# Attention scores and maximum products split into four 32-column strips each

### What is the reference?

```python
def _L0_xattn_ref(q, k, v):
    qh = q.reshape(B, S, KV, G, D).transpose(0, 2, 3, 1, 4)
    kh = k.reshape(B, S, KV, D).transpose(0, 2, 1, 3)
    vh = v.reshape(B, S, KV, D).transpose(0, 2, 1, 3)
    scores = jnp.einsum('bkgsd,bktd->bkgst', qh, kh) / scale
    weights = jax.nn.softmax(scores, axis=-1)
    out = jnp.einsum('bkgst,bktd->bkgsd', weights, vh)
    return out.transpose(0, 3, 1, 2, 4).reshape(B, S, E)
...
x = x + _L0_xattn_ref(_layernorm(x, axis=-1), ctx_512, ctx_512)
x = x + _L0_ffn_ref(_layernorm(x, axis=-1), ...)
```

### What was edited?

Each product of `score_for_max` and `score` is split along its stationary operand (the 128 output partitions) into four products of 32 output partitions, with the same moving operand. The outputs, their banks and the semaphores are the same; the last of the strips raises the semaphore. The first batch's maximum products (`first_scored`) and the transposes stay as they were.

```diff
+STRIPS = tuple(slice(c, c + 32) for c in range(0, P, 32))
...
                     for j in range(2):
-                        last = nc.tensor.matmul(ps_max[:, pair, j], q_stack[0:ROWS, n % 2, G * k + 2 * pair + j, st * P:(st + 1) * P],
-                                                k_stack[0:ROWS, n % 2, k, :], start=True, stop=True)
+                        for strip in STRIPS:
+                            last = nc.tensor.matmul(ps_max[strip, pair, j], q_stack[0:ROWS, n % 2, G * k + 2 * pair + j, st * P + strip.start:st * P + strip.stop],
+                                                    k_stack[0:ROWS, n % 2, k, :], start=True, stop=True)
                     last.then_inc(max_scored, 1)
...
                 for pair in range(2):
-                    last = nc.tensor.matmul(ps_score[:, tc, 2 * pair:2 * pair + 2, :], k_stack[:, n % 2, k, tc * P:(tc + 1) * P],
-                                            q_stack[:, n % 2, G * k + 2 * pair:G * k + 2 * pair + 2, :], start=True, stop=True)
+                    for strip in STRIPS:
+                        last = nc.tensor.matmul(ps_score[strip, tc, 2 * pair:2 * pair + 2, :], k_stack[:, n % 2, k, tc * P + strip.start:tc * P + strip.stop],
+                                                q_stack[:, n % 2, G * k + 2 * pair:G * k + 2 * pair + 2, :], start=True, stop=True)
                 last.then_inc(scored, 1)
```

### Where does the old version spend its time?

One profiled execution on the slowest core, in us unless ns is written; L12 is line 12 of the kernel. 1 busy time (PEld: TensorE's weight loads), 2 busy tenths in 40 slices (PEclk: granted clock), 3 DMA queues, 4 the chain that ended last, 5 costly groups with the idle time before them and its releaser, 6 DMA issues. The chain is left out here.

```text
span 810.0 us, 15654 instructions
## 1 busy us (share of the span) xinstructions
PE 739.3 (91%) x4924; PEld 563.0 (70%) x4925; DVE 461.9 (57%) x931; ACT 283.6 (35%) x430; POOL 336.9 (42%) x355
## 2 busy tenths in 40 slices
PE   1569899999999887899999999999999999799996
PEld 1223444444444345889999999999999998699996
DVE  6998788888889773753433333333333333255554
ACT  1016667767676752232312222222222222121120
POOL 3345356356464622722563166267071500222221
PEclk9999999999999997999999999999999999899999
DMA  8895566667696402641344487687376521224343
GB/s 308 206 301 150 142 169 199 166 183 214 163 282 168 135 2 97 195 167 78 163 147 150 122 248 222 206 242 229 138 218 202 171 79 40 78 94 127 120 126 104
DMA packets 115478, 132.65 MB, mean 164 GB/s; under 512 B 6032, under 2 KB 88464, under 8 KB 115440
## 3 DMA queue, kind: packets, MB, share of 16 engines
q1 hardware_dynamic: 90000, 72.12, 30.7%
q0 software_dynamic: 25440, 60.04, 24.4%
HBM read 82.85 MB, written 49.02 MB: 163 GB/s over the span
## 5 line engine op out<-in xcount | busy, mean ns | idle before, releaser
L596 DVE TENSOR_REDUCE maxes<-ps_max 128x2 f32<-128x512 f32 x224 | 149.9, 685 | 24.9 <-PE ps_max L868 22.6
L520 ACT ACTIVATE probs<-ps_score 128x1024 f32<-128x1024 f32 x128 | 131.1, 1024 | 73.9 <-PE ps_score L880 72.4
L1441 DVE TENSOR_TENSOR hiddena<-ps_ua,gateda 128x352 f32<-128x352 f32 x55 | 28.9, 525 | 173.8 <-ACT gateda L1398 173.8
L868 PE MATMUL ps_max<-k_stack,q_stack 96*128 96x256 bf16 x448 | 87.7, 278 | 6.6 <-DMA k_stack<-k_scr 3.4
L868 PEld LDWEIGHTS ps_max<-k_stack,q_stack 96*128 96x128 bf16 x448 | 33.9, 98 | 83.1 <-DVE maxes L596 35.1
L1039 POOL TENSOR_TENSOR w_lowa<-stagea,w_higha 128x1408 fp32r<-128x1408 f32 (+2 forms) x32 | 81.3, 2542 | 23.9 <-DMA w_higha<-in_L_ffn_w_gate_dram 23.2
L1398 ACT ACTIVATE gateda<-ps_ga 128x352 f32<-128x352 f32 x55 | 25.5, 463 | 181.8 <-PE ps_ua L1574 181.8
L893 PE MATMUL ps_out<-probs,v_aug 128*32 128x256 f32 x1024 | 81.6, 391 | 7.0 <-ACT out_t L513 7.0
L880 PE MATMUL ps_score<-q_stack,k_stack 98*128 98x512 bf16 x256 | 78.0, 386 | 1.3 <-DVE maxes L601 1.3
L1402 ACT ACTIVATE h_higha<-ps_ha 128x384 fp32r<-128x384 f32 x55 | 27.0, 491 | 101.8 <-PE ps_ha L1583 101.8
L1374 POOL DMA_INDIRECT y_inb<-y_sorted,slots x32 | 30.3, 948 | 74.9 <-DVE resultb L1479 69.5
(11 more groups left out here) (225 smaller groups left out, 1722.7 us busy)
## 6 DMA issues: line engine op xcount, KB each, us to landing
q_stack<-q_scr SPq DMA_DIRECT2D x16, 768.0 KB, 6.0
x_sorted<-zero SPq DMA_DIRECT2D x8, 1280.0 KB, 9.0
x_ina<-x_sorted SPq DMA_DIRECT2D x39, 256.0 KB, 2.7
y_sorted<-to_sorta SPq DMA_DIRECT2D x39, 256.0 KB, 2.1
q_scr<-q_part SPq DMA_DIRECT2D x8, 768.0 KB, 3.6
stagea<-in_L_ffn_w_gate_dram POOLq DMA_DIRECT2D x8, 704.0 KB, 4.8
stagea<-in_L_ffn_w_up_dram POOLq DMA_DIRECT2D x8, 704.0 KB, 5.9
w_higha<-in_L_ffn_w_gate_dram POOLq DMA_DIRECT2D x8, 704.0 KB, 5.7
```

Source lines behind the costliest of these rows:

```text
L520: nc.scalar.activation(probs[:, k % 2, tc], ps_score[:, tc], ACT.Exp, scale=SCALE).then_inc(exp_done, 1)
L596: nc.vector.tensor_reduce(maxes[:, k // HALF, st, h:h + 2], ps_max[:, pair], AX_X, ALU.max).then_inc(max_taken, 1)
L868: last = nc.tensor.matmul(ps_max[:, pair, j], q_stack[0:ROWS, n % 2, G * k + 2 * pair + j, st * P:(st + 1) * P], k_stack[0:ROWS, n % 2, k, ...
L1441: nc.vector.tensor_tensor(hidden[:, 0:HID], ps_u[:, 0:HID], gated[:], ALU.mult).then_inc(hidden_ready, 1)
```

### How fast was the old version?

| what | value |
|---|---|
| time, median of 3 (range) | 812.51 us (810.04 to 813.07) |
| profiled execution, time / span | 811.76 us / 810.0 us |
| TensorE matmul busy | 739.3 us (91%), 4924 instructions |
| TensorE weight load busy | 563.0 us (70%), 4925 instructions |
| VectorE busy | 461.9 us (57%) |
| ScalarE busy | 283.6 us (35%) |
| maximum products, L868 | x448, 87.7 us busy, 278 ns each |
| score products, L880 | x256, 78.0 us busy, 386 ns each |
| weighing products, L893 | x1024, 81.6 us busy, 391 ns each |

### What happened to the run time?

Change in run time: +1.8%.

| | before | changed |
|---|---|---|
| time, median (range) | 811.27 us (808.98 to 813.07), 4 runs | 827.5 us (820.04 to 830.38), 4 runs |
| ratio, 95% interval | | 1.0183 [1.0148, 1.0219] |
| span of the profiled execution | 810.0 us | 824.5 us |
| last weighing of the attention loop ends at | 295.1 us | 310.3 us |

The kernel is slower by 1.8%, where 1.7% faster was forecast. The loss lies in the attention loop: its last weighing ends 15.2 us later, against 14.5 us for the whole span.

The account below looks back on a forecast made before the run. TensorE was taken to bound the attention loop; 2.25 us saved a batch made 18 us at most over eight batches, of which 14 were taken, so 798 us, 8 times in 10 between 786 and 822.

Parts of the forecast that it names:

- TensorE sets the pace in the attention loop: Attention loop: TensorE is busy 48.1 of 50 us, against 41.4 to 42.6 for VectorE and about 35.4 for ScalarE.
- A change between 128-wide and 32-wide products costs 0.09 to 0.15 us, two per turn 0.25: Attention-loop turns: weight loads aren't hidden at tiling changes; nine turns of 16 save 0.25 us, 18 us at most.
- VectorE takes back a part; 14 of 18 us remain: Attention loop: VectorE's two reductions make 1.37 us a turn, above the 1.31 left to TensorE in a plain turn.
- The added products and weight loads cost nothing to issue: Each attention-loop turn: 18 more products and 18 weight loads, yet four strips of 256 columns should span what one product did.
- The strongest way to slower: Every strip product shows a 0.1 us weight load; 128 turns add 45 us; slower by over 0.5% had chance 0.20.

### Why was the prediction wrong?

The forecast was 798 us, 1.7% faster; the kernel got 1.8% slower. The main cause: the strips doubled TensorE's instructions in the attention loop, from about 1145 to 2300 in a pass over two batches (72 to 144 KB). The longer body was no longer held from one pass to the next. At the branch back TensorE stood still for 4.92 us, five shorter waits for instructions brought the sum to 11.9 us (none before), and the clock fell to 1.2 GHz. These facts carry it.

- The kernel took 1.0183 times the time of before [1.0148, 1.0219].
- With TensorE's loop written out and every strip kept, it took 1.0050 [1.0024, 1.0075]; the stall at the branch back was gone.
- With only the maximum products in strips, which saves hardly any change of tiling (body 120 KB), it took 1.0118 [1.0090, 1.0146], with a stall of 4.93 us at the branch back. With strips left out beside the 128-wide jobs (112 KB) the trace has one of 4.85 us; the time was 1.0138 [1.0108, 1.0167], but its executions spread from 809.42 to 825.66 us.
- With strips in few turns, so that the body has 90 or 103 KB, there was no fetch in the second pass until its end, no stall, and the kernel took 0.9950 [0.9933, 0.9967] and 0.9938 [0.9922, 0.9954].
- Each of the six waits for instructions in the changed kernel ends 1.2 to 1.6 us after a block of 16 KB of instructions has landed, and those away from the branch lie whole blocks of 256 instructions apart within a pass.

Point by point:

**TensorE sets the pace in the attention loop: right.** It was busy for 48.1 of 50 us, and when it stood still, all engines' busy time fell with it.

**A change between 128-wide and 32-wide products costs 0.09 to 0.15 us, two per turn 0.25: right in size, though the changes of two turns were miscounted.** A plain turn went from 1.55 to 1.31 us. With strips in the maximum products alone, where both changes remain, it took 1.52. The two turns with a job of the maxima had four changes, not two, and one of them went from 1.86 to 1.32 us; the forecast counted 0.25 for it. The Trainium skill, TensorEngine Tiling (Array Packing), section Key Properties, says that changing the tiling mode drains the TensorE; by that rule each change has a price, and the 0.24 us for two agrees.

**VectorE takes back a part; 14 of 18 us remain: nearly right in size.** With the shortest time of each turn a batch takes 28.1 us for 29.6, which is 1.5 us a batch and 12 us in eight. Some turns grew: turn 10 takes 1.70 us for 1.55, and in batch 3 TensorE's weight loads wait in it for the maxima to be taken (0.36 us) and for ScalarE's copy of the outputs (0.33 us).

**The added products and weight loads cost nothing to issue, as eight weight loads of a weighing are under way within 60 ns: the step that failed.** As a statement on issue it held: eight strips of a score group took 0.43 us. But it asked only how fast TensorE takes instructions it has, not whence they come, and so put the fetching of the longer loop at nothing, where the waits for instructions alone came to 11.9 us. The trace of before held the warning: the second pass of the loop ran from 148.9 to 208.5 us without fetching its instructions anew. The change adds 18 products and 18 weight loads a turn, so 36 instructions, and 1152 in a body of 32 turns, which had 1145. That sum was not made.

**The strongest way to slower, a weight load laid bare at every product (857 us): wrong mechanism.** No strip group grew. The kernel was slower for a reason that was not on the list.

How the 15.2 us in the loop add up, from the trace: 11.9 us of waits for instructions; 3.5 us more of waiting for the context load (5.9 for 2.4), of which the traces don't separate what shorter turns ahead of the load turn into waiting from what a slower load adds; and the lower clock. The clock stood at 1.2 GHz for 17.1 us in the loop, four times, each time beginning in or shortly behind a wait of 1.75 to 4.92 us (two for instructions, two for the context), and never in the loop before. TensorE was busy for about 14.8 us of it. A score group took 0.82 us there for 0.43, so about half of that time, 7.4 us, is the estimated cost. That makes 22.8 us; less the 15.2 lost, 7.6 us of the 12 that the turns could have gained are found in this one execution. The rest I can't place turn by turn.

On fetching the Trainium skill (Runtime: NRT & Kernel Launch, section Instruction fetch mechanics) says that instruction memory is filled in 16 KiB blocks of 256 instructions, 128 KiB of it for TensorE. The trace agrees with the block: 44 packets for 0.72 MB. The section also says that a taken branch to a target outside the current window of two pages forces a fetch before execution goes on. The changed kernel has such a fetch in the stall at its branch back, but the kernel before branched back over 72 KB, and the two with strips in few turns over 90 and 103 KB, all more than two pages, without a wait and without fetching the body anew; here the measurements decide. The same section says that crossing a block is mostly hidden; most crossings were, but waits of 0.7 to 3.0 us stood at five places away from the branch. It says as well that full unrolling is preferred; here that gave back about 1.3% where the body was not held, but the kernel before with its loop written out took 1.0084 [1.0052, 1.0116], so the measurement decides against it for a body that is held.

What stays open: why the straight-line fetches are at times late (3.0 us at 210.65, with the DMA engines 30% busy from 210 to 215 us). Why the kernel before is slower with its loop written out is argued only: the context's load took 4.5 to 5.2 us instead of 3.6 to 4.1 in every batch, with a block of instructions fetched up to 2.3 us ahead of it, which would fit a data transfer behind 16 KB of instructions on one DMA engine. The kernel with strips in seven turns has both cases in one trace: with a fetch begun 1.5 and 1.8 us ahead of the load, 4.6 and 4.7 us passed from its issue to the use of the context, and in the three batches without one ahead 3.5 to 3.9 us. No run moved the fetch alone.

### What carries over to other kernels?

Count instructions as well as time: where a change multiplies the instructions in a loop, multiply the body out in bytes and look in the trace whether the second pass is fetched. In this kernel 103 KB for TensorE were held and 112 KB were not, and beyond that line the stall and the lower clock cost more than the shorter turns gave. The way to keep a part of such a gain is to apply it only where it pays (24 of 96 products in strips gave 0.50%, 42 gave 0.62%, with overlapping intervals), and writing the loop out is no free escape.

### What did the runs show of the hardware that was not expected?

- TensorE's loop body was held over a pass at 72, 90 and 103 KB and fetched anew at 112, 120 and 144 KB. The stall at the branch back was 4.85, 4.93 and 4.92 us in these three, the same for each size. (72, 120 and 144 KB are counted in the traces, the others worked out from the added instructions, at 64 bytes each: 16 KB a block of 256.)
- In the changed kernel four waits of 1.75 to 4.92 us in otherwise dense work were met by 3.4 or 6.8 us at 1.2 GHz, so a stall can cost more than its own length. It isn't so each time: with all strips and the loop written out a wait of 1.93 us was not followed by a fall, while waits of 1.46 us (strips in seven turns) and 1.55 us (the kernel before, loop written out) were.
- Four strips of 32 columns with the same moving operand took together as long as one 128-wide product: eight strips of 256 columns 0.22 us, eight of 512 columns 0.43 us.
- A loop written out can cost without a wait that names instructions: the kernel before, with its loop written out, had more fetches, no wait on "issue" in the loop, and waited 6.7 us for the context load instead of 2.4.
- The waits for instructions lie whole blocks apart: in the changed kernel with its loop written out the four of them are 1792, 256 and 256 instructions apart, seven blocks and twice one.
